# Row maximum from the squares of the gate, and rows turned as int8 pairs in f16

**Trace summary.** How to read it: one execution, slowest core, us unless ns; L and a number is a source line. 1 busy time by engine, 2 the same in 40 slices (tenths; PEclk the granted TensorE clock), 3 DMA queues, 4 the chain that set the end, 5 groups by cost and what they waited for, 6 DMA issues and landing times.

```text
span 191.4 us, 4158 instructions
## 1 busy us (share of the span) xinstructions
PE 175.6 (92%) x1102; PEld 163.9 (86%) x1102; DVE 162.7 (85%) x389; ACT 134.3 (70%) x268; POOL 102.3 (53%) x303
## 2 busy tenths in 40 slices
PE   7538978699999999999999999999999999999873
PEld 4227956599999999999999999999999999999762
DVE  1036788899999999999999999999999999999981
ACT  3255765667777778887777777777777788887831
POOL 2284687535656666655555555556666665322230
PEclk9955999889999999999999999999999999999998
DMA  6965000211222223222222222212222241112203
GB/s 118 293 227 191 27 27 29 58 57 34 74 69 77 80 82 82 82 82 82 82 82 82 70 73 79 76 42 74 79 82 82 82 140 58 55 58 79 87 0 110
DMA packets 14842, 16.01 MB, mean 84 GB/s; under 512 B 1648, under 2 KB 14192, under 8 KB 14832
## 3 DMA queue, kind: packets, MB, share of 16 engines
q1 hardware_dynamic: 14832, 15.90, 27.7%
HBM read 11.70 MB, written 4.19 MB: 83 GB/s over the span
## 4 chain that ended last, share of the span: by engine, by line
DVE 40%; issue 22%; POOL 19%; PE 5%; ACT 5%; DMA 4%; DVEq 2%; SPq 1%; POOLq 0%; ACTq 0%
DVE g L573 15%; POOL rms L377 8%; DVE gq L630 7%; DVE hb L599 5%; DMA xT<-x_turned 4%; DVE step L616 3%; DVE gw L584 3%; POOL floor L381 3%; POOL sd L379 3%; DVE s L621 3%; POOL inv L371 3%; PE ps_x L429 2%; PE ps_h L414 2%; ACT iqT L524 2%; DVE gq L628 2%
## 5 line engine op out<-in xcount | busy, mean ns | idle before, releaser
L429 PE MATMUL ps_x<-w_hi,xqT 128*128 128x352 f32 x256 | 84.5, 331 | 4.5 <-DVE g L573 3.1
L429 PE MATMUL ps_x<-w_lo,xqT 128*128 128x352 f32 x256 | 83.1, 326 | 0.0
L429 PEld LDWEIGHTS ps_x<-w_hi,xqT 128*128 128x128 f32 x256 | 48.7, 190 | 6.4 <-issue 4.8
L554 ACT ACTIVATE gg<-g 128x704 f32<-128x704 f32 x32 | 25.4, 794 | 37.3 <-DVE g L573 37.3
L429 PEld LDWEIGHTS ps_x<-w_lo,xqT 128*128 128x128 f32 x256 | 48.7, 190 | 0.1
L457 PE MATMUL ps_out<-w_hi,iqT 128*128 128x256 f32 x210 | 47.3, 295 | 0.7 <-ACT iqT L524 0.7
L414 PE MATMUL ps_h<-w2c_sb,zT 128*128 128x256 f32 x128 | 35.8, 405 | 5.2 <-POOL zT L359 5.2
L457 PEld LDWEIGHTS ps_out<-w_hi,iqT 128*128 128x128 f32 x210 | 35.9, 191 | 0.9 <-ACT iqT L524 0.9
L365 POOL TENSOR_TENSOR var<-ss,eps_col 128x1 f32<-128x1 f32 x32 | 6.1, 192 | 49.7 <-ACT gg L554 49.7
L524 ACT ACTIVATE iqT<-ps_turn_g 128x512 fp32r<-128x512 int8 x64 | 30.7, 531 | 2.5 <-PE ps_turn_g L437 2.5
L414 PEld LDWEIGHTS ps_h<-w2c_sb,zT 128*128 128x128 f32 x128 | 24.4, 202 | 8.5 <-POOL zT L359 4.5
(11 more groups left out here) (56 smaller groups left out, 220.3 us busy)
## 6 DMA issues: line engine op xcount, KB each, us to landing
xT<-x_turned SPq DMA_DIRECT2D x32, 128.0 KB, 2.1
x_res<-x SPq DMA_DIRECT2D x32, 128.0 KB, 2.2
out<-y SPq DMA_DIRECT2D x32, 128.0 KB, 1.9
w_raw<-w SPq DMA_DIRECT2D x2, 704.0 KB, 7.8
w_raw<-w SPq DMA_DIRECT2D x1, 896.0 KB, 4.6
normw_rows<-norm_w SPq DMA_DIRECT2D x1, 352.0 KB, 5.6
w2c_sb<-w_cond SPq DMA_DIRECT2D x1, 256.0 KB, 4.9
embed_sb<-embed SPq DMA_DIRECT2D x1, 193.0 KB, 2.4
```

The source lines that it names most:

```text
L429: last = pe.matmul(ps[:, bank, 0:HB], xqT[:, t.j, k, :], w[:, part, k, cols], start=(n == 0), stop=(n == len(parts) - 1))
L554: act.activation(gg[:, t.j, :], g[:, t.j, :], ACT.Square, scale=H ** -0.5, accum_out=ss[:, t.j:t.j + 1]).then_inc(ss_ready, 1)
```

**Old kernel.**

| what | value |
|---|---|
| time, median of 3 | 193.35 us (193.22 to 194.47) |
| profiled execution | 193.41 us |
| its span in the trace | 191.4 us |
| TensorE busy | 175.6 us, 92% |
| VectorE busy | 162.7 us, 85% |
| ScalarE busy | 134.3 us, 70% |
| GpSimd busy | 102.3 us, 53% |
| mean granted TensorE clock | 0.961 |

**Reference program.**

```python
h = relu(((N * x + sum_over_tokens(x)) * relu(cond @ W3 + b3)) @ W2 + b2)   # N = 32, D = 256
def quant(v):                                     # per row
    s = 127 / clip(max(abs(v)), 1e-5)
    return clip(round(v * s), -128, 127) / s
x1, x3 = split(quant(h) @ w13.T)                  # 2 x 704 columns
gated = relu(x1) ** 2 * x3
inner = gated * rsqrt(mean(gated ** 2) + 1e-5) * norm_w
out = x + quant(inner) @ w2.T
```

**Change tried.** The product gw and its absolute maximum are replaced. ScalarE's squares of the gate (gg, already computed for the sum of squares) are multiplied with squared norm weights by one VectorE instruction that also takes the maximum; scale and floor are then kept squared, and GpSimd takes the power -0.5. The rounding multiplies gate, scale and norm weights in one instruction per piece, three pieces, and is moved to the step after. The norm weights are squared once by GpSimd. The int8 values are turned in pairs, as f16, in three transposes of the gated rows rather than two, and the hidden rows as int8 pairs in one f16 transpose. The down product has five whole chunks and one shared one.

```diff
@@ -67,15 +66,15 @@
     H = w13.shape[3]
     KD = D // P
     HALF = P // 2
-    WHOLE = 4
-    DENSE = WHOLE * P
-    REST = (H - DENSE) // HALF
-    CHUNKS = WHOLE + REST
+    WHOLE = H // P
+    PAIRED = 2 * KD * P
+    CHUNKS = WHOLE + 1
+    TURNS = CHUNKS // 2
     TILES = B * N // P
     PER = P // N
     HB = H // 2
...
             return ctx.enter_context(nc.semaphore(name))
 
 
-        ident = sb("ident", [P, P])
+        ident = sb("ident", [P, P], F16)
         zeros = sb("zeros", [P, BANK], F16)
         embed_sb = sb("embed_sb", [P, B + D + KD])
         cond_sb, w3_sb, b3_sb = embed_sb[:, 0:B], embed_sb[:, B:B + D], embed_sb[:, B + D:B + D + KD]
         w2c_sb = sb("w2c_sb", [P, KD, D])
         b2_rows = sb("b2_rows", [P, D])
         normw_rows = sb("normw_rows", [P, H])
+        normw_squared = sb("normw_squared", [P, H])
         minus_half = sb("minus_half", [P, 1])
         eps_col = sb("eps_col", [P, 1])
         floor_col = sb("floor_col", [P, 1])
...
@@ -120,16 +120,15 @@
         zT = sb("zT", [P, 2, KD, PER, N])
         hb = sb("hb", [P, 2, D])
 
-        hq = sb("hq", [P, 2, D], I16)
+        hq = sb("hq", [P, 2, D], I8)
         xqT = sb("xqT", [P, 2, KD, P], F32R)
         r = sb("r", [P, 2, H])
         rr = sb("rr", [P, 2, H])
         g = sb("g", [P, 2, H])
         gg = sb("gg", [P, 2, H])
-        gw = sb("gw", [P, 2, H])
-
-
-        gq = sb("gq", [P, 2, 2 * P])
+
+
+        gq = sb("gq", [P, 2, 2 * TURNS * P], I8)
         iqT = sb("iqT", [P, 2, CHUNKS, P], F32R)
         y = sb("y", [P, 4, D])
...
         ps_x3 = psum("ps_x3", [P, 2, BANK])
         ps_h = psum("ps_h", [P, BANK])
-        ps_turn_h = psum("ps_turn_h", [P, BANK])
-        ps_turn_g = psum("ps_turn_g", [P, BANK])
+        ps_turn_h = psum("ps_turn_h", [P, 2 * BANK], F16)
+        ps_turn_g = psum("ps_turn_g", [P, 2 * BANK], F16)
         ps_out = psum("ps_out", [P, BANK])
         turn_h = ps_turn_h[:, 0:P]
-        turn_g = ps_turn_g[:, 0:2 * P]
+        turn_g = ps_turn_g[:, 0:TURNS * P]
 
...
@@ -308,13 +305,11 @@
         def _(pool):
 
             pool.memset(ident[:], 0.0).then_inc(pool_const, 1)
-            for column, number in ((minus_half, -0.5), (eps_col, NORM_EPS), (floor_col, QUANT_FLOOR), (per_qmax, 1.0 / QMAX)):
+            for column, number in ((minus_half, -0.5), (eps_col, NORM_EPS), (floor_col, (QUANT_FLOOR / QMAX) ** 2), (per_qmax, 1.0 / QMAX)):
                 pool.memset(column[:], number).then_inc(pool_const, 1)
             pool.wait_ge(pool_const, 5)
             pool.affine_select(out=ident[:], in_=ident[:], compare_op=ALU.not_equal, fill=1.0, base=0,
                                pattern=[[-1, P]], channel_multiplier=1).then_inc(ident_ready, 1)
-            for j in range(2):
-                pool.memset(gq[:, j, :], 0.0).then_inc(gq_filled, 1)
...
@@ -330,14 +325,6 @@
 
 
             def step(s):
-                t = s.ahead(-TURN_BEHIND)
-                if t.live:
-                    col = slice(t.j, t.j + 1)
-
-                    done(pool, step2_ready, t)
-                    if t.ahead(2).live:
-                        done(pool, y_ready, t.ahead(-2))
-                    pool.tensor_tensor(inv2[:, slot(t):slot(t) + 1], step2[:, col], rms[:, col], ALU.mult).then_inc(inv2_ready, 1)
                 if s.first_is(-2):
                     split_up(0, 1)
                 t = s.ahead(SCALE_AHEAD)
@@ -358,31 +345,42 @@
                     done(pool, total_q_ready, t)
                     pool.tensor_tensor(zT[:, t.j, :, :, :], zT[:, t.j, :, :, :], total_q[:, t.j, :, :].unsqueeze(3).to_broadcast([P, KD, PER, N]),
                                        ALU.add).then_inc(zT_ready, 1)
+                if s.first_is(0):
+                    pool.wait_ge(normw_loaded, 16)
+                    pool.tensor_tensor(normw_squared[:], normw_rows[:], normw_rows[:], ALU.mult).then_inc(normw_squared_ready, 1)
                 t = s
                 if t.live:
                     col = slice(t.j, t.j + 1)
+
                     done(pool, ss_ready, t)
                     pool.tensor_tensor(var[:, col], ss[:, col], eps_col[:], ALU.add).then_inc(var_ready, 1)
+                    done(pool, var_ready, t)
+                    pool.tensor_tensor(floor[:, col], var[:, col], floor_col[:], ALU.mult).then_inc(floor_ready, 1)
+                    pool.tensor_tensor(rms[:, col], var[:, col], minus_half[:], ALU.pow).then_inc(rms_ready, 1)
                 t = s.ahead(COND_AHEAD)
                 if t.live:
                     col = slice(t.j, t.j + 1)
 
                     done(pool, hb_ready, t)
                     pool.tensor_tensor(inv1[:, t.q:t.q + 1], hmax[:, col], per_qmax[:], ALU.mult).then_inc(inv1_ready, 1)
+                if s.first_is(0):
+                    split_down(0, 2)
+                if s.first_is(1):
+                    split_down(2, 4)
                 t = s
                 if t.live:
                     col = slice(t.j, t.j + 1)
 
-                    done(pool, var_ready, t)
-                    pool.tensor_tensor(rms[:, col], var[:, col], minus_half[:], ALU.pow).then_inc(rms_ready, 1)
+                    done(pool, step_squared_ready, t)
+                    pool.tensor_tensor(s2[:, col], step_squared[:, col], minus_half[:], ALU.pow).then_inc(s2_ready, 1)
+                    done(pool, s2_ready, t)
+                    pool.tensor_tensor(step2[:, col], step_squared[:, col], s2[:, col], ALU.mult).then_inc(step2_ready, 1)
+                    done(pool, step2_ready, t)
                     done(pool, rms_ready, t)
-                    pool.tensor_tensor(sd[:, col], var[:, col], rms[:, col], ALU.mult).then_inc(sd_ready, 1)
-                    done(pool, sd_ready, t)
-                    pool.tensor_tensor(floor[:, col], sd[:, col], floor_col[:], ALU.mult).then_inc(floor_ready, 1)
-                if s.first_is(0):
-                    split_down(0, WHOLE // 2)
+                    done(pool, y_ready, t.ahead(-UNROLL))
+                    pool.tensor_tensor(inv2[:, t.q:t.q + 1], step2[:, col], rms[:, col], ALU.mult).then_inc(inv2_ready, 1)
                 if s.first_is(1):
-                    split_down(WHOLE // 2, WHOLE)
+                    split_down(4, WHOLE)
 
             run(pool, step)
 
...
-                pe.transpose(turn_h, hq[:, t.j, :].bitcast(F32), ident[:]).then_inc(turn_h_ready, 1)
+                pe.transpose(turn_h, hq[:, t.j, :].bitcast(F16), ident[:]).then_inc(turn_h_ready, 1)
 
             def up(t, part, bank, ps):
...
 
-                done(pe, rest_ready, t.ahead(-1))
+                done(pe, iqT_ready, t.ahead(-1))
                 done(pe, gq_ready, t)
-                for k in range(2):
-                    last = pe.transpose(turn_g[:, k * P:(k + 1) * P], gq[:, t.j, k * P:(k + 1) * P], ident[:])
+                pairs = gq[:, t.j, :].bitcast(F16)
+                for k in range(TURNS):
+                    last = pe.transpose(turn_g[:, k * P:(k + 1) * P], pairs[:, k * P:(k + 1) * P], ident[:])
                 last.then_inc(turn_g_ready, 1)
 
             def down(t):
@@ -450,10 +449,8 @@
                 else:
                     done(pe, r_ready, Tile(0, TILES - 1))
                 ps = product_bank(t)
-                parts = [(k, w) for k in range(WHOLE) for w in (w2_hi, w2_lo)] + [(k, w2_hi) for k in range(WHOLE, CHUNKS)]
+                parts = [(k, w) for k in range(WHOLE) for w in (w2_hi, w2_lo)] + [(WHOLE, w2_hi)]
                 for n, (k, w) in enumerate(parts):
-                    if k == WHOLE:
-                        done(pe, rest_ready, t)
                     last = pe.matmul(ps[:, 0:D], iqT[:, t.j, k, :], w[:, k, :], start=(n == 0), stop=(n == len(parts) - 1))
                 last.then_inc(out_ready, 1)
 
@@ -519,9 +516,8 @@
 
             def leave_turn(t):
                 done(act, turn_g_ready, t)
-                for k, first, count, ready in ((0, 0, WHOLE, iqT_ready), (1, WHOLE, REST, rest_ready)):
-                    signed = turn_g[:, k * P:(k + 1) * P].bitcast(I8).rearrange("p (n b) -> p b n", b=WHOLE)
-                    act.activation(iqT[:, t.j, first:first + count, :], signed[:, 0:count, :], ACT.Copy).then_inc(ready, 1)
+                act.activation(iqT[:, t.j, :, :].rearrange("p (k b) n -> p k b n", b=2),
+                               turn_g.bitcast(I8).rearrange("p (k n b) -> p k b n", k=TURNS, b=2), ACT.Copy).then_inc(iqT_ready, 1)
 
             def step(s):
...
                     done(act, turn_h_ready, t)
-                    act.activation(xqT[:, t.j, :, :], turn_h.bitcast(I16).rearrange("p (n k) -> p k n", k=KD), ACT.Copy).then_inc(xqT_ready, 1)
+                    act.activation(xqT[:, t.j, :, :], turn_h.bitcast(I8).rearrange("p (n k) -> p k n", k=KD), ACT.Copy).then_inc(xqT_ready, 1)
                 if s.first_is(-1):
...
                     done(act, g_ready, t)
+                    done(act, peak_ready, t.ahead(-2))
```

(94 more changed lines are left out.)

**Effect.** The edit cost 2.2% of the run time.

The changed kernel takes 197.66 us (median of 4, 196.99 to 198.16) against 193.28 us for the kernel before in the same runs: a ratio of 1.0216, 95% interval 1.0178 to 1.0255. It is slower by about 2%. Ratios are taken over the fast runs alone, so that they are not exactly the quotients of the medians, and one slow run (203.53 us, one of four of the kernel before with a maximum of two SBUF inputs) counts in none. The profiled execution took 196.99 us, with a span of 194.9 us.

What follows compares the result with a forecast made beforehand. TensorE, always busy between 45 and 160 us at about 5.1 us a tile, was the bound, VectorE nearly full. 193.35 - 2.2 (turning) - 1.5 (filling) + 0.5 (end) = 190.2 us, range 187.3 to 193.5.

Steps and rivals of the forecast that it cites:

- The step that failed: Steady stretch, 45 to 160 us: VectorE's saving only makes slack, as TensorE's 16 up, 4 conditioning and 11 down products stay.
- What saves TensorE 0.07 us a tile: TensorE's turning: four f16 transposes for three f32 ones, 0.27 us of 0.34 us; 2.2 us less over 32 tiles.
- VectorE gives up about 1 us a tile: VectorE, each tile: loses gw, gmax and a reciprocal, gains a fused maximum of 0.95 us; rounding costs about the same.
- The filling, 1.5 us less: Between 25 and 45 us, TensorE idle 4 of 20: VectorE's saving and a shorter down-weight split win about 1.5 us.
- the end, 0.5 us more: Last tile goes serially through squares, maximum, a power of 0.55 us and the rounding: about 0.5 us more.
- The rival: GpSimd's second power and products make a loop over TensorE's 5.1 us: about 197 us; slower by over 1% given 0.13.

**Why the prediction was wrong.**

The prediction was 190.2 us with a range of 187.3 to 193.5 us; the kernel took 197.66 us against 193.28 us before. It had called this the less likely side: GpSimd's added work making a loop longer than TensorE's step, 197 us.

**The main cause.** VectorE's new maximum has two inputs in SBUF (the squares and the squared norm weights), and a GpSimd instruction that starts while it runs does not get on: a product on one column took 858 ns (median) instead of 190. That product stands in a loop of GpSimd and VectorE which this stretched to 5.30 us a step, over the 5.03 us that TensorE needs. With a plain maximum over the squares alone, one input in SBUF, that product took 190 ns and the kernel 189.03 us. That edit also drops the maximum's write of 704 columns; a VectorE instruction that writes as many, but has one of its two inputs in PSUM, did not hold a product that started 0.30 us into it (0.19 us).

The new rounding has two inputs in SBUF as well and holds two more products of the same loop: one on one column took 0.51 us or more in 18 of 22 steps, and 0.19 us in the four in which it started ahead of the rounding's piece; one for the conditioned input took 0.73 us instead of 0.62. By an estimate from these rows (the next instruction starts 0.47 us after the first of them instead of 0.19) this adds 0.39 us to the 5.30, and without it the loop would be 4.91 us, also under 5.03. No run took the rounding's second input away alone. So the maximum's hold is shown to be needed for the loss; whether it would have been enough without the rounding's stays open.

The Trainium skill, in "SBUF — State Buffer", section "Who interferes with whom", states that a VectorE instruction with two SBUF inputs contends with a GpSimd instruction that reads SBUF. By that rule GpSimd's product would be held by the fused maximum and not by the plain one, and the trace agrees: 858 ns with two inputs, 190 ns with one.

**The step that failed.** The prediction said that in the steady stretch the change "only makes slack, because TensorE's products stay the same". It priced VectorE's new maximum by its 704 columns (rightly: 872 ns before, 882 ns after) and the new rounding at no change, and put what they do to GpSimd at nothing, without a reason. In the steady stretch a step went from 5.093 to 5.281 us; 25 steps of 0.19 us are 4.7 us.

**What saves TensorE 0.07 us a tile.** Right. The four f16 transposes instead of three f32 ones were put at 0.07 us a tile less. With the one-input maximum, where TensorE sets the pace, the step is 5.027 us against 5.093: 0.066 us. In the changed kernel itself none of it shows, since TensorE waits.

**VectorE gives up about 1 us a tile.** Wrong in size. The weighted gate and its maximum went, but the rounding, put down as four pieces at no change, grew: it has three, and they take 743, 414 and 643 ns in the mean, 1.80 us together, where the two pieces before took 572 and 413 ns. At their shortest the three take 1.42 us together and the two before 0.89, so 0.5 us of it is their own. The long ones run beside GpSimd's products for the conditioned input; that these hold them was read from the timeline and not tested alone. VectorE's busy time in the 115 us fell by 9.5 us, and part of that is because fewer steps fit: per step of 5.093 and of 5.281 us it fell from 4.87 to 4.62 us, about 0.25 us and not 1. VectorE's own time is off the path that sets the end; what its instructions do to GpSimd is not.

**The filling, 1.5 us less, and the end, 0.5 us more.** The first up product of tile 4 starts 1.2 us earlier, near the 1.5, but this is in part luck: between 25 and 45 us the granted clock was 1.00 in the profiled execution of the changed kernel and 0.91 in that of the kernel before. With the two small VectorE instructions swapped the clock there was 0.91 too, and that product started at 40.59 us after 40.85, only 0.26 us earlier. With the one-input maximum and the clock at 1.00 it started at 38.20 us, 1.5 us ahead of the changed kernel, so GpSimd was held in the filling too. From the first up product of tile 29 to the end it is 23.1 us after 23.2, so the 0.5 us did not come. The last gate is followed by 1.1 us more (11.3 against 10.2 us, from its start), among it a sum on one column that took 1.04 us beside the last piece of the rounding before and the last maximum behind it, and a power of 0.55 us; but the last steps are shorter, 4.23 us instead of 4.59, since VectorE no longer sets their pace.

**The rival.** The rival, that GpSimd's second power and its products make a loop longer than TensorE's step, named a time of 197 us. That was close, and its loop through GpSimd and VectorE is the one in the chain, but that the size came out is luck, since its reason was not enough: with the second power and the two products in place and only the maximum's second input gone, GpSimd waited 0.6 us a step (14.1 us over 23) and TensorE set the pace. Taking the 0.67 us of the hold from the loop of 5.30 us leaves 4.63 us, worked out from the rows, which is below 5.03. So in these runs the added work alone does not make the loop longer than TensorE's step; the hold does. In the kernel before, without any added work, a second input cost as much a step (5.093 to 5.268 us).

**How narrow it was.** With VectorE's squared step made ahead of a small reciprocal, two instructions swapped and nothing left out, the kernel took 191.68 us, 1.2% faster than the kernel before (ratio 0.9879, interval 0.9826 to 0.9931). The same maximum then starts 0.19 us after the product it used to hold, and holds another for 0.27 us. The kernel before with a two-input maximum, and GpSimd's work as it was, took 201.92 us against 193.60 us: the two-input maximum costs there too, on another of GpSimd's products (191 to 416 ns).

**What to carry to other kernels.**

When two VectorE instructions are fused into one, count its inputs in SBUF: if the new one has two and GpSimd starts a small instruction while it runs, price that one as lasting until VectorE's ends. Do the same for every other instruction that the change gives a second input, as the rounding here. Then add up every loop through the two engines, with the holds in it, and compare it with the step of the engine that sets the pace. Here a loop of 4.63 us was over a step of 5.03 us once a hold of 0.67 us was added. Where a loop comes out too long, the order of small instructions may be enough to move a hold to where there is slack, as the swap here shows.

**What the runs showed that was not expected.**

- Which of the two engines starts first matters, to some 0.05 us. In the kernel before with a two-input maximum, GpSimd's power on one column had started 0.10 us ahead of the maximum; it took its 0.55 us and the maximum its 0.88 us, side by side. In the changed kernel with the squared step first, a power that started 0.05 us ahead did the same (108.01 against 108.06 us), but another that started 0.05 us ahead took 1.33 us (176.64 against 176.69 us), and one that started 0.12 us behind took 1.20 us (58.21 against 58.09 us). The Trainium skill, "SBUF — State Buffer", section "SBUF: two separate sides", states that the one that starts first has the ports for the whole instruction and the other blocks fully; here the measurement differs for a power of one column that starts first, since the maximum was not blocked by it, and it decides. No run here shows why.
- A held GpSimd product on one column ended 0.05 us after the VectorE instruction that held it, in each of the three kernels shown, whichever product it was: 106.83 against 106.78 us, 103.68 against 103.63 us, 108.99 against 108.94 us, and behind the rounding 98.77 against 98.72 us. A held power ended 0.4 us after it (59.41 against 59.00 us).
- The changed kernel's steps are uneven: its gates follow each other at 5.31, 5.30, 5.65 and 4.66 us in the four steps of a round, while TensorE's need is the same in each. The kernel before has one long step in a round too (5.03, 5.02, 5.00 and 5.39 us), but no short one; that the short one comes of the hold, which falls on another product in one step of four, was not tested.
